# Identity products ahead of the first expert's rows, and two reorderings, in a four-layer audio tower

**Trace summary.** How to read it: one execution, slowest core, us unless ns; L and a number is a source line. 1 busy time by engine, 2 the same in 40 slices (tenths; PEclk the granted TensorE clock), 3 DMA queues, 4 the chain that set the end, 5 groups by cost and what they waited for, 6 DMA issues and landing times. The chain is left out here.

```text
span 1163.1 us, 22539 instructions
## 1 busy us (share of the span) xinstructions
PE 1056.3 (91%) x9478; PEld 868.3 (75%) x9478; DVE 812.6 (70%) x1526; ACT 475.3 (41%) x758; POOL 201.3 (17%) x169
## 2 busy tenths in 40 slices
PE   5799989989899999999999999979989897569997
PEld 4688866767656559879698786857757786469997
DVE  6877776868776654625558368997988877656774
ACT  3565554376222214304132142212227665336654
POOL 1101112300420110000000002344550102511111
PEclk7899999989999999999999999999997998779999
DMA  8760005000000000000000000100012000439992
GB/s 297 247 220 5 2 2 224 1 1 1 1 1 1 0 1 1 2 1 2 1 1 3 1 2 1 46 1 1 1 50 97 1 2 14 172 108 341 343 348 102
DMA packets 29078, 76.83 MB, mean 66 GB/s; under 512 B 5411, under 2 KB 22116, under 8 KB 23346
## 3 DMA queue, kind: packets, MB, share of 16 engines
q1 hardware_dynamic: 26274, 72.32, 17.1%
q0 software_dynamic: 2704, 3.06, 0.8%
HBM read 57.93 MB, written 18.40 MB: 66 GB/s over the span
## 5 line engine op out<-in xcount | busy, mean ns | idle before, releaser
L771 POOL TENSOR_TENSOR var_eps<-moments,c_eps 92x4 f32<-92x4 f32 x27 | 7.1, 263 | 545.8 <-DVE mean L1976 545.7
L1434 PE MATMUL ps<-work,w2a 128*128 128x368 f32 x256 | 80.3, 473 | 3.6 <-issue 3.6
L1434 PEld LDWEIGHTS ps<-work,w2a 128*128 128x128 f32 x256 | 48.3, 190 | 33.6 <-issue 4.2
L937 PE MATMUL ps<-xT_rounded,w2a_rounded 128*128 128x368 f32 x256 | 63.8, 339 | 1.1 <-DVE xT_low L2014 1.0
L1040 PE MATMUL ps<-ident,work 92*92 92x92 f32 x512 | 51.5, 254 | 10.9 <-ACT work L1626 5.7
L1626 ACT ACTIVATE work<-work 92x736 f32<-92x736 f32 x64 | 52.3, 819 | 22.1 <-DVE work L2165 21.6
L1659 ACT COPY work<-ps 92x736 f32<-92x736 f32 x64 | 47.0, 770 | 31.6 <-PE ps L1040 31.0
L1040 PEld LDWEIGHTS ps<-ident,work 92*92 92x92 f32 x512 | 44.3, 130 | 19.8 <-issue 10.8
L1985 DVE TENSOR_TENSOR h<-h,ps 92x1024 f32<-92x1024 f32 x19 | 23.1, 1215 | 49.1 <-PE ps L1446 24.2
L1475 PE MATMUL ps<-wf,work 128*92 128x256 f32 x192 | 47.0, 386 | 7.0 <-DVE h L2588 5.4
L1275 PE MATMUL ps<-xT,wf 128*128 128x368 f32 x144 | 50.8, 495 | 0.0
(11 more groups left out here) (358 smaller groups left out, 2771.6 us busy)
## 6 DMA issues: line engine op xcount, KB each, us to landing
w2a<-in_W SPq DMA_DIRECT2D x18, 1024.0 KB, 7.7
sorted_x<-zrow SPq DMA_DIRECT2D x108, 130.0 KB, 2.6
w<-in_W SPq DMA_DIRECT2D x10, 1024.0 KB, 6.9
wf<-in_W SPq DMA_DIRECT2D x10, 1024.0 KB, 7.8
w2a<-in_w2a SPq DMA_DIRECT2D x1, 4096.0 KB, 12.0
w2a<-in_w SPq DMA_DIRECT2D x2, 1280.0 KB, 5.3
work<-sorted_x SPq DMA_DIRECT2D x19, 130.0 KB, 6.0
wf<-in_wf SPq DMA_DIRECT2D x1, 2316.5 KB
```

The costliest lines, as they stand in the source:

```text
L937: last = pe.matmul(out_, lhs(a, kb).bitcast(F32R), rhs(b, kb).bitcast(F32R), start=(n == 0 and kb == 0), stop=(n == 2 and kb == KB - 1))
L1434: last = pe.matmul(pb[:, m, 0:CH], wt[:, j, m * P:(m + 1) * P], a2_uv[:, b, j, :], start=(b == 0 and j == 0), stop=(b == 1 and j == 7))
```

**Old kernel.**

- time, median of 3 (lowest, highest): 1173.79 us (1165.97, 1176.34)
- the profiled execution: its time, its span: 1164.87 us, 1163.1 us
- PE busy; DVE busy; ACT busy: 1056.3 us (91%); 812.6 us (70%); 475.3 us (41%)
- PE idle before the gate transposes of ffn 1 (L1266): 2.96 us
- PE idle before the first transposes of `expert` (L1492): 10.31 us
- granted clock 301 to 304 us, 304 to 308, 308 to 312: 0.98, 0.59, 1.00
- granted clock 995 to 1005 us, 1005 to 1030: 0.93, 0.50
- granted clock 1030 to 1032 us, 1032 to 1150: 0.77, 1.00
- PE busy 1045 to 1150 us: 105.00 of 105.00 us

**Task.**

```python
# layer 1: the gates of all 8 experts, two of them not zero for a token
y = sum(gate[:, e] * (silu(x @ W1[e]) @ W2[e]) for e in range(8)) + shared(x)
# layer 3: the expert of the highest probability
e = argmax(softmax(x @ Wr)); y = p[e] * (gelu(x @ W1[e]) @ W2[e])
```

**Patch.** In `ffn1`, for the first chunk only, `hidden(0, 0)` is issued on PE before `gates_T(0)`, and the stage's list of units has them in that order. In `tile_T(0)` of `expert`, PE takes the slot first, runs 28 products of the identity with itself into the slot's second bank, which nothing reads, and then waits for the normalised rows. In `attention(3)`, `places` is cut in two: `bases` (the running counts of each expert) and the rest; at the end of the stage the first piece's rows are normalised between the two for the piece before.

```diff
+UNREAD = 28
...
         "ffn1": [x for u in U for x in
-                 [("gT", u), ("h", u, 0), ("g", u, 0)] + [("yr", u - 1)] * (u > 0) +
+                 ([("gT", u), ("h", u, 0)] if u > 0 else [("h", u, 0), ("gT", u)]) + [("g", u, 0)] + [("yr", u - 1)] * (u > 0) +
...
                 for u in range(UNROLL):
-                    gates_T(u)
-                    hidden(u, 0)
+                    if u == 0:
+                        hidden(u, 0)
+                        gates_T(u)
+                    else:
+                        gates_T(u)
+                        hidden(u, 0)
                     pe.wait_ge(gT_low, u + 1)
                     gates(u, 0)
...
             def tile_T(n):
+                pb = slots.take(pe, ("xT", n))
+                if n == 0:
+                    for _ in range(UNREAD):
+                        pe.matmul(pb[:, 1, 0:P], ident[:, :], ident[:, :], start=True, stop=True)
                 pe.wait_ge(tile_normed, n + 1)
-                pb = slots.take(pe, ("xT", n))
...
-            def places(p):
-
+            def bases(p):
                 slots.emptied(v, ("pre", p.n))
-                at = p.here
                 for g in range(p.groups):
                     n = p.all.start + g
                     chain(v.tensor_tensor(r_base[:, n + 1, :], r_base[:, n, :], r_in[:, 1, E3 * g:E3 * g + E3], ALU.add))
+
+            def places(p):
+
+                at = p.here
                 chain(v.tensor_tensor(r_at[:, at], r_in[:, 0, 0:E3 * p.groups].rearrange("p (g e) -> p g e", e=E3),
...
                     counts_in(late)
+                    bases(late)
+                    norm_rows(first)
                     places(late)
-                    norm_rows(first)
                     norm_rows(second)
```

More of the change, by code:

```diff
@@ L2210, in attention @@
                         counts_in(ranked)
+                        bases(ranked)
                         places(ranked)
@@ L2231, in attention @@
                     counts_in(first)
+                    bases(first)
                     places(first)
@@ L2234, in attention @@
                     counts_in(second)
+                    bases(second)
                     places(second)
```

**Predicted.** PE was taken to wait for a PSUM slot at ffn 1's head and for routing on DVE, scatters and a load before the first expert's rows. +1.2 - 0.75 - 0.3 = +0.15 us, nothing measurable: 1174 us, range 1166 to 1179.

**Outcome.** About level: a run takes 0.44% more time than it did.

| | before | after |
|---|---|---|
| time, median of 20 runs (lowest, highest) | 1172.76 us (1164.89, 1176.34) | 1175.24 us (1167.36, 1180.37) |
| ratio to before, 95% interval | | 1.0044 (1.0025 to 1.0063) |
| the profiled execution: its time, its span | 1164.87 us, 1163.1 us | 1176.78 us, 1175.0 us |
| PE busy | 1056.3 us (91%) | 1073.3 us (91%) |

The change costs 0.44%, about 5 us. The two profiled executions lie 12 us apart, more than twice that: before is near the low end of its 20 runs, after is above its median. So the stretches that the change touches are compared, each from an instruction that it does not touch.

The account below looks back on a forecast made before the run.

Parts of the forecast that it names:

- the hidden products start no sooner: Head of ffn 1: at list index 0 they get slot 0, wait for DVE's same addition to h and start at 304.0.
- the cost of the late transposes: ffn 1: gate transposes about 4.0 us later, PE waits for DVE's two splitting instructions: about 1.2 us of new idle time.
- 0.75 us from normalising the first piece earlier: Routing at attn3's end: four predecessors in places move behind the first piece's normalisation; 0.75 us less, passed on to the scatters.
- 0.3 us from the unread products: First expert tile ends 2 us sooner, but the next waits for DVE's split; only two transposes pass on about 0.3 us.
- the danger that they last too long: Before the first expert rows: clock at half through all 28 unread products, ending 2 us after the rows; time 1177 us.

**Why the prediction was near, and which term was too small.**

The forecast was no measurable change, +0.15 us in sum, 1174 us; measured are 1175.24 us and a ratio of 1.0044 (1.0025 to 1.0063), a small loss. The median named lies close to the measured one in part by luck: it starts from the median of three times before, 1173.79 us, and over 20 runs that kernel has 1172.76 us, so that +0.15 us would have meant 1172.9 us. The range, 1166 to 1179 us, was as wide as the spread of single runs and would have held a loss of 5 us as well as none.

The main cause of the loss is the new order in ffn 1 together with the new list of units: with these alone the kernel took 1.0040 (1.0015 to 1.0064) of the time before, and with the same order on PE and the old list 0.9998 (0.9982 to 1.0014). The hidden products issued first start no sooner, since the new list gives them the slot that DVE frees last. DVE's split of the gates, which needs the transposes behind them, comes 2.3 us later in the profile of the whole change (4.0 us with order and list changed alone, where the products ran at half clock). DVE and POOL pass that delay on, us for us, to the second chunk of the stage.

- Right: the hidden products start no sooner. It was said that at index 0 of the list they get slot 0, which DVE frees as it adds to h; PE's idle time stayed 2.96 us, and with the old list and the same order on PE they started before that addition.
- Too small: the cost of the late transposes was put at 1.2 us, PE's wait for the two DVE instructions that split the gates. That wait came (1.18 us), with the transposes 2.5 us later and not 4.0 us as was said, because the products ahead of them ran at full clock. But the wait was not all. The step that failed was to price the delay by PE's next wait and not to ask whom it delays behind DVE. DVE's split and statistics set off POOL's 17 us row of work. DVE's first gating instruction of the second chunk started 1.5 us later after the addition to h, and POOL held it 0.7 us longer (1.91 us instead of 1.21 us, for 0.24 us of work; 0.24 us once POOL's row was cut short). PE's wait in front of the second chunk's gates grew from 1.67 to 2.38 us. From the addition to h to those gates it was 38.28 us and became 40.50 us: 2.2 us, not 1.2.
- Right: 0.75 us from normalising the first piece earlier. From the second piece's addition to h to the first expert rows' normalisation it was 24.75 us, 23.98 us with the whole change and 24.12 us with this part alone; the ratio of that part, 0.9992 (0.9976 to 1.0009), is too coarse to show it.
- Right for the part alone, and not in the whole change: 0.3 us from the unread products, since the second expert tile waits for DVE's weight split and not for the first tile. With them alone the first tile ran at full clock and the second began 0.2 us sooner. In the profile of the whole change the clock fell again, as the rows came, the first tile took 6.69 us instead of 5.67 us, and the second waited for it: it began 0.55 us later, not 0.3 us sooner. The forecast had named only the danger that they last too long; they ended 2 us before the rows in both.

The traces account for 2.2 + 0.5 - 0.8 = 2 us of the whole change's loss and 4.0 us of that of order and list alone, while the ratios say 5.2 us (2.9 to 7.4) and 4.7 us (1.8 to 7.5). The part between is not located. The profiles of the three kernels with a changed order and POOL's row as before had 10 us at half clock in a stretch of ffn2 near 790 us, where the three without it had 0, 0 and 3.4 us; the two with POOL's row cut short had 6.8 and 3.4 us. Between the same two additions to h around it 18.0 us went by in the first three, 13.7 us in the two with none, and 15.0 to 15.2 us in the rest. Against the changed order as its cause stands that the kernel with the old list had these 18.0 us too, and its median of 12 runs is that of before. Whether the changed order brings this about or single profiles happened to fall so stays open.

**What to carry to other kernels.**

Price a delay by what it sets off and not by the next wait of the busiest engine: measure in the trace from a fixed instruction to the next place where the engines meet, here 36.1 us further on, and see whether the distance is constant. Where slots are dealt by place in a list, an instruction issued earlier also gets another slot, and may wait for the same release as the one that it overtook. Work that keeps TensorE's clock up pays only as far as TensorE is what the next stage waits for; here 1.9 us of faster products gave 0.2 us.

**What the runs showed of the hardware.**

A DVE instruction can be stretched by POOL to many times its length. The 92x32 tensor_scalar at the head of the second chunk's gating took 0.79, 1.19, 1.21, 1.91, 1.97 and 1.98 us in the six kernels with POOL's row as before, ended within 0.1 us of POOL's bias each time, and took 0.24 us in the two in which POOL was idle by then. One 92x256 tensor_scalar of the normalisation, 0.40 us elsewhere, took 4.35 us beside POOL's rstd and two casts. Not every instruction of POOL does this: in the first chunk the 92x32 tensor_scalar was issued amid POOL's rstd (at 298.67, POOL's from 298.23 to 299.23, in the kernel before) and took 0.23 us. A tensor_tensor of DVE with an operand in PSUM took 0.92 us beside POOL's subtractions and also without them.

The Trainium skill, SBUF — State Buffer, section "Who interferes with whom", says that VectorE's tensor_scalar can run in a two-port mode that takes a port pair shared with GpSimd, and that the one that issues second is then blocked in full. The traces agree for the stretched instructions: they are of that kind, were issued while POOL worked, and the gating's ended with POOL's bias (328.11 and 328.08). The first chunk's 0.23 us beside rstd does not fit the rule, as far as the recorded spans of POOL, which are rough, can say.

The same kernel's times lie 11 us apart (1164.89 to 1176.34 us, 20 runs), and 8 records of hidden products took from 2.6 to 5.0 us, at full and at half clock. After the same 1.19 us wait for the first gates, in the same order of work, the next hidden products took 4.38 us in one profile (old list) and 2.74 us in another (old list, POOL's row cut short). A wait of one engine can so cost more than itself, in one execution and not in the next.
